# Graph stages of a four-layer graph and expert network: other engines for masks and roots, fp32 products, another order

**Trace summary.** One profiled execution on the slowest core, in us unless ns is written; L12 is line 12 of the kernel. 1 busy time (PEld: TensorE's weight loads), 2 busy tenths in 40 slices (PEclk: granted clock), 3 DMA queues, 4 the chain that ended last, 5 costly groups with the idle time before them and its releaser, 6 DMA issues.

```text
span 1296.7 us, 23196 instructions
## 1 busy us (share of the span) xinstructions
PE 755.5 (58%) x5593; PEld 500.0 (39%) x5594; DVE 929.3 (72%) x3054; ACT 530.1 (41%) x907; POOL 710.7 (55%) x638
## 2 busy tenths in 40 slices
PE   3444444534899999971663563553662097787600
PEld 2243333434455555531552452442552054343300
DVE  4378888863799999973787787696774287666515
ACT  2133333321456556532654554554552064344300
POOL 1247777776166666672234624635534457777750
PEclk9655666665899999995765766765765599999955
DMA  8823222113523222206133132132100443333129
GB/s 257 216 79 104 101 99 102 38 45 136 158 85 89 84 87 87 73 19 194 38 112 100 54 111 104 53 106 92 34 12 28 157 115 111 98 108 103 43 72 317
DMA packets 109674, 130.32 MB, mean 100 GB/s; under 512 B 25151, under 2 KB 68042, under 8 KB 109618
## 3 DMA queue, kind: packets, MB, share of 16 engines
q1 hardware_dynamic: 82994, 89.76, 22.8%
q0 software_dynamic: 18176, 35.72, 8.3%
q10 hardware_dynamic: 8448, 4.20, 1.1%
HBM read 84.44 MB, written 48.82 MB: 103 GB/s over the span
## 4 chain that ended last, share of the span: by engine, by line
DVE 23%; POOL 23%; issue 21%; PE 20%; SPq 4%; DMA 4%; ACT 3%; DVEq 1%; POOLq 1%; ACTq 0%
POOL slots L473 10%; POOL ys L505 8%; DVE stage L1278 2%; PE ps L834 2%; PE ps L836 2%; PE ps L835 2%; DVE xr L1028 2%; PE ps L845 2%; PE ps L846 2%; PE ps L847 2%; POOL adjF L456 2%; DMA stage<-ys 2%; DVE xs L1155 2%; PE ps L820 2%; DVE ix L1058 1%
## 5 line engine op out<-in xcount | busy, mean ns | idle before, releaser
L473 POOL DMA_INDIRECT slots<-rows,posi x192 | 199.3, 1038 | 234.7 <-DVE posi L1083 177.8
L505 POOL DMA_INDIRECT ys<-eb,idc x160 | 165.2, 1032 | 111.6 <-DVE eb L1232 46.8
L614 ACT ACTIVATE eb<-ps,bcur 128x512 f32<-128x512 f32 x234 | 160.5, 688 | 151.0 <-PE ps L836 148.2
L505 POOL DMA_INDIRECT ys<-upd,idc x152 | 157.3, 1035 | 56.3 <-issue 41.4
L1222 DVE TENSOR_TENSOR adjF<-eb,adjI 128x512 f16<-128x512 f32 x234 | 163.9, 701 | 8.0
L715 PE MATMUL ps<-idf,xn 128*128 128x128 f32 x128 | 35.4, 431 | 136.6 <-ACT xn L541 136.5
L1221 DVE CAST adjI<-eb 128x512 f16<-128x512 f32 x234 | 101.8, 435 | 6.5 <-ACT eb L614 6.3
L845 PE MATMUL ps<-adjI,wx 128*128 128x512 f16 x234 | 90.5, 387 | 7.0 <-DVE adjF L1222 7.0
L834 PE MATMUL ps<-xTr,wx 128*128 128x512 f16 x234 | 90.7, 388 | 1.2 <-issue 1.1
L846 PE MATMUL ps<-adjF,wx 128*128 128x512 f16 x234 | 90.3, 386 | 0.0
L835 PE MATMUL ps<-xTr,wx 128*128 128x512 f16 x234 | 90.3, 386 | 0.0
(11 more groups left out here) (192 smaller groups left out, 2090.7 us busy)
## 6 DMA issues: line engine op xcount, KB each, us to landing
adjI<-in_adj_dram SPq DMA_DIRECT2D x32, 1024.0 KB, 6.3
rows<-slots SPq DMA_DIRECT2D x78, 288.0 KB, 2.9
eb<-ys SPq DMA_DIRECT2D x32, 256.0 KB, 3.2
stage<-ys SPq DMA_DIRECT2D x32, 256.0 KB, 5.8
slots<-padr SPq DMA_DIRECT2D x18, 288.0 KB, 2.5
out_dram<-xs ACTq DMA_DIRECT2D x16, 256.0 KB, 6.0
stage<-in_L_ffn_W_dram SPq DMA_DIRECT2D x3, 1024.0 KB, 10.0
slots<-rows,posi POOLq DMA_INDIRECT x192, 2.3
```

Source lines behind the costliest of these rows:

```text
L473: nc.gpsimd.indirect_dma_start(slots[l], bass.IndirectOffsetOnAxis(ap=posi[w][:, c:c + 1], axis=0), rows[w][:, c * ROW:(c + 1) * ROW].bitc ...
L505: nc.gpsimd.indirect_dma_start(ys[l], bass.IndirectOffsetOnAxis(ap=idc[k][:, h:h + 1], axis=0), yrow[k][:, h * D:(h + 1) * D], None, bound ...
L614: nc.scalar.activation(hbuf(q), bank(q), ACT.Gelu, bias=bcur[k4][:, c:c + 1], scale=1.0 / WS).then_inc(S["gelu"], 1)
```

**Timings so far.**

| | before |
|---|---|
| median of 3 runs | 1296.51 us |
| profiled execution: its span | 1296.7 us |
| busy over the span: TensorE, VectorE, ScalarE, GpSimd | 58%, 72%, 41%, 55% |
| chain of waits, shares of the span | VectorE 23%, GpSimd 23%, issue 21%, TensorE 20% |
| stage A: start of VectorE's first product evacuation of pair 2, and of the last one of pair 7 | 92.1 us, 262.5 us |
| stage C: start of the routing normalisation of one pair and of the next | 742.9 us, 792.8 us |
| TensorE's granted clock in most of stages A and C | 0.56 to 0.70 of full |

**Reference program.**

```python
x = x + L0_gnn(layernorm(x), adj)    # relu(x@W_upd + mean over neighbours of x@W_msg + bias)
x = x + L0_ffn(layernorm(x))         # scores x@Wr+br, top 2 of 8 experts, weighted: W2 . gelu(W1 . xn)
x = x + L1_gnn(layernorm(x), adj)    # Wh = x@W.T; e = leaky_relu(s1_i + s2_j); masked softmax; elu(att @ Wh)
x = x + L1_ffn(layernorm(x))         # top 2 of 8 experts, unweighted
# adj: 16 x 512 x 512, int32 of 0 and 1
```

**Modification.** The masks move from GpSimd to ScalarE (a copy in A, a scale and offset in C). Inverse roots of the routing statistics, and those of stage A's graph layer, move from GpSimd's power to a shift and three Newton steps on VectorE; only the graph roots of C stay on GpSimd. All statistics of stage A's graph layer are taken ahead of the loop. The projections and scores use one fp32 product where a high and a low fp16 part took three, so the passes on VectorE that made the low parts go; the bias of the update is added by a TensorE product with a row of ones, and ScalarE evacuates the update. The prefix sums over the eight tiles of a pair take 9 products for 44. The order of the work on every engine is another one; in C the first projection and the transposes of the next pair are done inside the current step.

```diff
-            def masks(S, i, used, add, mult, dt):
-                for j in range(2):
-                    b = 2 * i + j
-
-                    wait_alone(pool, (S[f"adj{j}"], 16 * i + 16), (S[used], b - 1))
-                    nc.gpsimd.tensor_scalar(adjF[j][:, :].bitcast(dt), adjI[j][:, :], add, mult, ALU.add, ALU.mult
-                                            ).then_inc(S["conv"], 1)
...
-            def norm_power(S, i):
-                pool.wait_ge(S["u"], i + 1)
-                nc.gpsimd.tensor_tensor(rc[:, :], uc[:, :], mhalf[:, 0:TP], ALU.pow).then_inc(S["r"], 1)
-
-            def route_power(l, p):
-                pool.wait_ge(R[l]["u"], p + 1)
-                n = 2 * TP if l == 0 else TP
-                nc.gpsimd.tensor_tensor(rr[:, 0:n], ur[:, 0:n], mhalf[:, 0:n], ALU.pow).then_inc(R[l]["r"], 1)
...
             def body_a(i, p, w):
+                if p is not None:
+                    scatter(0, p, w)
+
+            def body_c(i, p):
                 if more(i):
-                    norm_power(A, i + 1)
-                    masks(A, i + 1, "agg", 0.0, 1.0, F16)
-                if p is not None:
-                    scatter(0, p, 0, 4, w)
-                if i is not None:
-                    route_power(0, i)
-                if p is not None:
-                    scatter(0, p, 4, K * TP, w)
-
-            def body_c(i, p):
-                if p is not None:
-                    route_power(1, p)
-                if i is not None:
-                    masks(C, i, "bias", -1.0, -NEG, BF16)
-                if p is not None:
-                    scatter(1, p, 0, TP + 1)
-                if more(i):
-                    norm_power(C, i + 1)
-                if p is not None:
-                    scatter(1, p, TP + 1, K * TP)
+                    norm_power(i + 1)
+                if p is not None:
+                    scatter(1, p)
...
+            def mask(S, b, j, n):
+
+                if S is A:
+                    wait(act, A["agg"], b - 1)
+                    act.wait_ge(A[f"adj{j}"], 16 * n + 16)
+                    nc.scalar.activation(adjF[j][:, :], adjI[j][:, :], ACT.Copy).then_inc(A["conv"], 1)
+                else:
+                    wait(act, C["sum"], b - 1)
+                    act.wait_ge(C[f"adj{j}"], 16 * n + 16)
+                    nc.scalar.activation(adjF[j][:, :].bitcast(BF16), adjI[j][:, :], ACT.Identity,
+                                         bias=off[:, 0:1], scale=-NEG).then_inc(C["conv"], 1)
...
+                v = ps[:, 2:4, :].rearrange("p k (h d) -> p (k h) d", h=2)[:, :, D:2 * D]
+                nc.scalar.activation(v3(upd[j][:, :], D), v, ACT.Copy).then_inc(A["upd"], 1)
...
-                    xh, xl = xTr[:, 2 * t * P:(2 * t + 1) * P], xTr[:, (2 * t + 1) * P:(2 * t + 2) * P]
-                    nc.tensor.matmul(o, xh, wR[l][0][:, :], start=True, stop=False)
-                    nc.tensor.matmul(o, xh, wR[l][1][:, :], start=False, stop=False)
-                    last = nc.tensor.matmul(o, xl, wR[l][0][:, :], start=False, stop=True)
+                    last = nc.tensor.matmul(ps[:, 1, t * E:(t + 1) * E], xTr[:, t * P:(t + 1) * P], wR[l][:, :],
+                                            start=True, stop=True)
...
-                for t in range(TP):
-                    o = ps[:, 1, (TP + t) * E:(TP + t + 1) * E]
-                    nc.tensor.matmul(o, low[:, P:2 * P], run[l][:, :], start=True, stop=False)
-                    for s in range(t):
-                        nc.tensor.matmul(o, low[:, P:2 * P], mk[:, s * E:(s + 1) * E], start=False, stop=False)
-                    last = nc.tensor.matmul(o, low[:, 0:P], mk[:, t * E:(t + 1) * E], start=False, stop=True)
-                last.then_inc(R[l]["pf"], 1)
+                o = TP * E
+                nc.tensor.matmul(v3(ps[:, 1, o:2 * o], E), low[:, P:2 * P],
+                                 run[l][:, :].rearrange("p (t e) -> p t e", t=1).to_broadcast([P, TP, E]), start=True, stop=False)
+                for d in range(1, TP):
+                    nc.tensor.matmul(ps[:, 1, o + d * E:2 * o], low[:, P:2 * P], mk[:, 0:(TP - d) * E], start=False, stop=False)
+                nc.tensor.matmul(ps[:, 1, o:2 * o], low[:, 0:P], mk[:, :], start=False, stop=True).then_inc(R[l]["pf"], 1)
...
-                    xh, xl = xTh[j][:, t * P:(t + 1) * P], xTl[j][:, t * P:(t + 1) * P]
-                    nc.tensor.matmul(o, xh, wA[0][:, :], start=True, stop=False)
-                    nc.tensor.matmul(o, xh, wA[1][:, :], start=False, stop=False)
-                    last = nc.tensor.matmul(o, xl, wA[0][:, :], start=False, stop=True)
+                    nc.tensor.matmul(o, xT[j][:, t * P:(t + 1) * P], wA[:, :], start=True, stop=False)
+                    last = nc.tensor.matmul(o[:, D:2 * D], one[:, :], gb[:, :], start=False, stop=True)
...
+            def rsqrt(y, v, n):
+
+                y, v = y[:, 0:n], v[:, 0:n]
+                h, g = tN[0][:, 0:n], tN[1][:, 0:n]
+                ch(nc.vector.tensor_scalar(h.bitcast(I32), v.bitcast(I32), 1, None, ALU.arith_shift_right))
+                ch(nc.vector.tensor_scalar(y.bitcast(I32), h.bitcast(I32), -1.0, float(0x5F3759DF), ALU.mult, ALU.add))
+                for _ in range(3):
+                    ch(nc.vector.scalar_tensor_tensor(g, y, -0.5, y, ALU.mult, ALU.mult))
+                    ch(nc.vector.tensor_tensor(g, g, v, ALU.mult))
+                    last = nc.vector.scalar_tensor_tensor(y, g, 1.5, y, ALU.add, ALU.mult)
+                    ch(last)
+
+            def graph_a(lo, hi):
+
+                for p in range(lo // TP, hi // TP):
+                    ch(sums_of(p * TP, range(TP)))
+                    ch(moments(mvA, 2 * p * TP))
+                var = v3(mvA[:, 2 * lo:2 * hi], 2)
+                ch(nc.vector.tensor_scalar(col(nA[:, lo:hi]), var[:, :, 1:2], EPS, None, ALU.add))
+                rsqrt(rA[:, lo:hi], nA[:, lo:hi], hi - lo)
+                nc.vector.scalar_tensor_tensor(col(nA[:, lo:hi]), var[:, :, 0:1], -1.0, col(rA[:, lo:hi]),
+                                               ALU.mult, ALU.mult).then_inc(A["nm"], 1)
...
-            def lo_part(S, i):
-                for j in range(2):
-                    b = 2 * i + j
-                    dve.wait_ge(S["hi"], b + 1)
-                    wait(dve, S["proj"], b - 1)
-                    nc.vector.tensor_tensor(xTl[j][:, :], bank((0, 6)[j]), xTh[j][:, :], ALU.subtract).then_inc(S["lo"], 1)
...
+            graph_a(NT // 4, NT)
...
-                nc.vector.tensor_tensor(v3(upd[j][:, :], D), pv[:, :, D:2 * D],
-                                        gb[:, :].rearrange("p (o d) -> p o d", o=1).to_broadcast([P, T, D]),
-                                        ALU.add).then_inc(A["upd"], 1)
...
             def body_a(i, p, w):
-                if i is not None:
-                    a_parts(2 * i, 0)
                 if p is not None:
                     if isinstance(p, int) and p == 0:
 
...
                         dve.wait_ge(W_[0]["g"], 1)
                     route_norm(0, p)
                 if i is not None:
+                    a_parts(2 * i, 0)
                     a_parts(2 * i + 1, 1)
                 if p is not None:
+                    route_choose(0, p)
                     route_rows(0, p, w)
                 if i is not None:
                     a_sum(2 * i, 0)
-                    if isinstance(i, int) and i == 1:
-                        for q in range(1, 4):
-                            dve.wait_ge(s_x[q], 16)
-                if more(i):
-                    graph_statistics(A, i + 1)
-                if p is not None:
-                    route_choose(0, p)
+                if p is not None:
+                    route_places(0, p, w)
                 if i is not None:
                     a_sum(2 * i + 1, 1)
-                if more(i):
-                    graph_shift(A, i + 1)
-                if p is not None:
-                    route_places(0, p, w)
-                if i is not None:
                     route_stats(0, i)
                 if p is not None:
                     weights_lo(0, p)
-                if more(i):
-                    lo_part(A, i + 1)
-
-            graph_shift(A, 0)
-            lo_part(A, 0)
-            pairs_by_two(dve, body_a, ch, 48)
+
+            pairs_by_two(dve, body_a, ch, 64)
...
             def body_c(i, p):
                 if p is not None:
                     route_norm(1, p)
-                if i is not None:
-                    c_sums(2 * i, 0, 0)
-                    c_sums(2 * i, 0, 1)
-                if p is not None:
+                if i is None:
+                    route_choose(1, p)
                     route_rows(1, p)
-                if i is not None:
-                    c_sums(2 * i, 0, 2)
-                    c_sums(2 * i, 0, 3)
-                    c_bias(2 * i, 0)
+                    route_places(1, p)
+                    return
+                for t in range(T):
```

(147 more changed lines are left out.)

200 lines of the change are left out of this document (98 added, 102 removed).

**Forecast.** The prediction took VectorE and GpSimd together to bound both graph stages. From 1296.5 us it took 40 for stage A and 68 for stage C, giving about 1190 us, range 1155 to 1235.

**After the run.** Run time went up by 4.9%.

| | before | after |
|---|---|---|
| median | 1297.01 us (4 runs, 1295.5 to 1297.71) | 1361.26 us (4 runs, 1355.47 to 1365.26) |
| ratio | | 1.0492, 95% interval 1.0464 to 1.052: slower |
| span of the profiled execution | 1296.7 us | 1353.6 us |
| VectorE first writes the table of experts behind A ("end of A") | 301.8 us | 348.7 us |
| from there to the same table behind C ("A to C") | 703.8 us | 714.7 us |

A step is here the mean distance between the starts of the routing normalisation on VectorE over six steps (A: 62.7 to 258.1 us before, 70.6 to 294.6 after; C: 644.7 to 942.2 before, 701.0 to 1006.4 after). Of the 56.9 us by which the profiled span grew, 46.9 lie before the end of stage A, 10.9 between the ends of A and C (the first expert stage included), and behind C the kernel is 0.9 us shorter.

What follows compares the result with a forecast made beforehand.

Steps and rivals of the forecast that it cites:

- 40 to be gained: Stage A: 6.5 us gained per pair of graphs over the six steps from pair 2 on, 40 us.
- 68 to be gained: Stage C: 8.5 us gained per pair over eight pairs, 68 us.
- VectorE loses about 7.5 us of work per pair in A: Stage A: VectorE loses 3.8 slowing, 1.4 low parts, 1.4 bias additions, 3.2 graph statistics; Newton steps add 2.2.
- the forecast's 3.8: Stage A: VectorE slowed about 3.8 us per pair while GpSimd makes two masks of 1.89 us.
- TensorE's fp32 projections and bias products add some 3 us, and 6.5 us a pair are gained: Stage A: the products add some 3 us in the serial path from projection to sum; 6.5 us per pair taken.
- The statistics ahead of the loop come out even: Start of A: statistics of 48 tiles cost about 19 us, but pair 1 waits for GpSimd until 62 us anyway.
- C gains 8.5 us a step: Stage C: slowing 3.2, root waits 5.9, low parts 1.4 go; Newton adds 2.0, ScalarE's masks some waits; 8.5 per pair.
- The rival with VectorE's block of places, rows and statistics: Stage C, follow-up theory: the 6.2 us block starves ScalarE and TensorE; spreading it cuts 50.9 to 46 to 48; no chance given.
- the 2.6 of the forecast's terms: Stage C, VectorE's work per step: slowing 3.2 and low parts 1.4 go, Newton steps add 2.0.
- its waits for GpSimd's roots, 5.9 us a step in the forecast: Stage C: VectorE's waits for two GpSimd roots, 16.8/4 + 6.7/4 = 5.9 us per pair, were to go.
- The strongest way to a slower kernel: ScalarE's masks delay exponentials and evacuations; half-clock fp32 products and statistics lengthen A 5 us a pair; C gains nothing: 1335 us, slower 0.05.

Runs made afterwards that it cites:

- The moves alone: Kernel before, its order and split fp16 products kept, with only masks on ScalarE and routing-statistics roots by Newton steps on VectorE: 1277.22 us against 1294.76.

**Why the prediction was wrong.**

The forecast was 1190 us from 1297, range 1155 to 1235; the change took 1361.26 us against 1297.01. The main cause is stage A's fp32 products: with single fp16 products in place of the fp32 projections, bias products and scores, and everything else as changed, the end of stage A came at 304.6 us instead of 348.7 (301.8 before), and the kernel took 1295.56 us. Beside it, ScalarE's and TensorE's new order in stage C took back a gain of 42.8 us: with that order alone put back, the stretch from the end of A to the end of C took 671.9 us instead of 714.7 (703.8 before). Against the forecast stage A missed by 87 us (40 to be gained, 46.9 lost) and the stretch behind it by 79 (68 to be gained, 10.9 lost).

**VectorE loses about 7.5 us of work per pair in A.** Right in kind, 1.1 us too large. Over six steps VectorE was busy 157.7 us before and 119.5 after, 26.3 and 19.9 us a step. First the kernel before, then after (TensorE, its weight loads, VectorE, ScalarE, GpSimd, granted clock, DMA):

```profile
62.70:258.10 195.40, 94.36 (x1038) 75.89 (x1039) 157.73 (x667) 68.91 (x114) 136.87 (x109) 0.60 0.26 89
70.60:294.60 224.00, 134.59 (x822) 103.87 (x822) 119.50 (x601) 90.13 (x138) 85.43 (x86) 0.68 0.23 80
```

GpSimd's masks had slowed VectorE, and they are on ScalarE now. But the forecast took the mean of 1870 ns for what most additions into xs take. In the kernel before there are two sorts: 0.69 us, and 4.1 to 4.6 us for one that falls on GpSimd's two masks, which happened once in four of the six steps.

```profile
110.18 3.76 POOL L456 TENSOR_SCALAR adjF<-adjI 128x2048 f16<-128x2048 int32 x2
110.42 4.06 DVE L1155 SCALAR_TENSOR_TENSOR xs<-upd,xs 128x512 f32 x1 [0.16 <-DVE upd L1150]
134.40 0.69 DVE L1155 SCALAR_TENSOR_TENSOR xs<-upd,xs 128x512 f32 x1
...
173.87 4.67 DVE L1065 TENSOR_TENSOR oh<-io,ixf 128x64 f32<-128x64 f32 x2
```

In the other two steps the masks met the pair of comparisons that finds the chosen experts (oh): 4.67 and 1.93 us, and 0.36 with the masks moved away. Together that is some 3.4 us a pair for the forecast's 3.8, so the sum was near although its reading was not. After the change the addition's mean is 692 ns, and with only the masks and the routing roots moved it is 693. The Trainium skill, "SBUF — State Buffer", section "Who interferes with whom", says that the two engines contend only for a port pair that they share, by an exclusive lock, and that a VectorE instruction with two SBUF inputs contends with a GpSimd instruction that reads SBUF. The trace agrees for this addition of two SBUF inputs: 4.06 us beside 3.76 us of masks, 0.69 away from them.

**TensorE's fp32 projections and bias products add some 3 us, and 6.5 us a pair are gained.** This is the step that failed, in size and in kind. The sum does not close either: 7.5 less 3 is 4.5, and nothing tells why 6.5 was taken. Before, a graph's projection was 12 fp16 products in 2.6 us, 5.1 us for the pair; here the first and the last of the twelve:

```profile
154.06 0.40 PE L765 MATMUL ps<-wA,xTh 128*128 128x256 f16 x1 [1.99 <-DVE xTl L1008]
...
156.38 0.42 PE L767 MATMUL ps<-wA,xTl 128*128 128x256 f16 x1
```

After, the first projection takes 4.2 us and the second 7.3 in some steps and 4.9 in others, so the pair 4 to 6.4 us more. The scores, which the forecast put at nothing, went from 0.6 us in a step of before (24 fp16 products, from 168.65 us) to 3.4 or 1.8. TensorE in one step of A of the kernel after (start, busy us, line):

```profile
183.70 1.97 PE L749 MATMUL ps<-idf,xr 128*128 128x128 f32 x8 [11.48 <-DVE xr L1057]
185.46 1.06 PE L781 MATMUL ps<-wA,xT 128*128 128x256 f32 x2
186.45 0.79 PE L782 MATMUL ps<-gb,one 1*128 1x128 f32 x2
...
192.80 3.58 PE L756 MATMUL ps<-wR,xTr 128*128 128x8 f32 x16
...
207.45 0.70 PE L781 MATMUL ps<-wA,xT 128*128 128x256 f32 x2 [0.25 <-ACT xT L540]
208.08 0.48 PE L782 MATMUL ps<-gb,one 1*128 1x128 f32 x2
```

A product of 256 columns and its bias take 0.63 + 0.41 us in the first projection and, in this step, 1.15 + 0.72 in the second, start to start. The difference is the clock. The next view has the two projections as stretches; the number before the DMA share is the granted clock.

```profile
185.40:192.80 7.40, 7.40 (x19) 3.90 (x17) 0.00 (x0) 0.65 (x2) 5.57 (x7) 0.50 0.17 56
207.40:211.60 4.20, 4.15 (x16) 2.36 (x16) 1.79 (x11) 4.20 (x5) 0.00 (x0) 1.00 0.05 18
```

TensorE had waited 11.5 us for the routing normalisation before the second projection, and it got 0.50 of its clock, the 1.2 GHz level; the first projection, right behind the aggregations and the graph transposes, got the 2.4 GHz level. The new order puts the normalisation, the transposes, the second projection and its evacuation one behind the other, so the longer product shows in full. VectorE's waits for the evacuated projection, 110 to 250 us (us in total, times, longest), before and after:

```profile
DVE hl L1138 <- ACT hh L575: 18.4, 8, 3.0
DVE hl L1167 <- ACT hh L579: 34.8, 4, 10.0
```

VectorE stood idle for 6.3 us of a step before and for 17.4 after: the 6.4 us of freed work became idle time, and 4.7 more came on top. With the bias product left out the step was 34.2 us instead of 37.3, with fp16 products 32.6. With every engine back in the old order and the fp32 products kept it was 35.8, so in A the order is worth 1.5 us a step and the products 4.7; the two are not independent, as both lengthen the same path. The Trainium skill, "FP8 and Floating Point Precision", section "TensorE Precision Notes", says that a true fp32 product takes four passes through the array. No run here shows the passes; in time the trace has more than four to one, 1.15 us for 256 columns at the 1.2 GHz level, weight loads included, against 0.21 for an fp16 product of the same size before at the same level.

How much the clock makes can be read inside one execution. The six steps of A of the kernel after took 35.4, 39.2, 36.0, 39.0, 35.9 and 38.4 us. In the three long ones the whole second projection ran at the 1.2 GHz level, 7.3 us; in the three short ones the clock rose after its first product, and it took 4.7 to 4.9. The second projection and the scores of a long and of a short step as stretches:

```profile
185.40:196.20 10.80, 10.80 (x34) 7.30 (x33) 0.69 (x1) 3.94 (x11) 6.41 (x7) 0.50 0.16 52
149.20:155.90 6.70, 6.70 (x34) 4.47 (x33) 0.52 (x1) 2.27 (x6) 5.13 (x6) 0.86 0.19 62
```

The same 34 records took 4.1 us longer at 0.50, and the step 3 us. Two more runs of the same instructions in A agree, 18 steps in all: 35.4 to 36.0 us where the clock rose, 38.4 to 40.2 where it did not. With six short steps the mean would be 35.8 us, so 1.5 of the 4.7 us come from the steps in which the clock stayed down, and 3.2 are there in the short steps too. From the second step on TensorE had waited 10.6 to 11.6 us ahead of the transposes in both sorts, so what decides between them stays open, and so does what a transposition and a first product at the 2.4 GHz level would give back.

**The statistics ahead of the loop come out even.** About right: they took 17 us, from 29.9 to 47.0 us, for the 19 of the forecast. The first normalisation of a routed pair came at 70.6 us instead of 62.7, but most of that is the products' again: with fp16 products and the statistics still ahead it came at 65.0, and in the kernel before with only masks and routing roots moved, and the statistics in the loop, at 65.6. So A's 46.9 us are 7.8 to this point, 28.6 in six steps and 10.4 behind them, and single fp16 products gave back 5.6, 28.3 and 10.2.

**C gains 8.5 us a step.** This failed too: the forecast put the new order of ScalarE and TensorE at nothing, and it cost 6.1 us a step. With it put back a step took 44.8 us, 4.8 below before; as changed it took 50.9. The moves alone, in the kernel before, gave 2.6. The next pair's normalisation went between the exponentials of two tiles on ScalarE. ScalarE of the kernel after, and the VectorE maximum that waits for it:

```profile
830.75 3.17 ACT L530 ACTIVATE xn<-xs,nm,rc 128x128 f32 x8
833.83 0.71 ACT L671 ACTIVATE stage<-stage,rowb 128x512 f32<-128x512 f32 x1
834.44 0.71 ACT L672 ACTIVATE stage<-stage,rowb 128x512 f32<-128x512 f32 x1
```

```profile
835.18 0.69 DVE L1313 TENSOR_TENSOR stage<-stage 128x512 f32<-128x512 f32 x1 [2.98 <-ACT stage L672]
```

Eight activations, 3.17 us, and 3.0 us of wait. VectorE's waits in 140 us of stage C, first after, then with the two engines' order put back:

```profile
DVE rowb L1318 <- PE ps L931: 14.7, 15, 2.7
DVE stage L1313 <- ACT stage L672: 9.4, 6, 3.0
DVE xs L1327 <- ACT eb L665: 5.2, 6, 1.2
DVE lg L1082 <- PE ps L756: 4.8, 3, 1.6
```

```profile
DVE rowb L1312 <- PE ps L926: 13.3, 18, 1.2
DVE xs L1321 <- ACT eb L665: 1.8, 3, 0.6
```

The waits for exponentials (9.4) and for scores (4.8) are gone, those for the ELU's exponential fell from 5.2 to 1.8 us. The scores have the clock in them too. After, the early projection leaves TensorE nothing to do at the end of the step, and it idles until the transposes of the routing:

```profile
804.39 1.97 PE L749 MATMUL ps<-idf,xr 128*128 128x128 f32 x8 [10.68 <-DVE xr L1057]
807.04 3.58 PE L756 MATMUL ps<-wR,xTr 128*128 128x8 f32 x16 [0.69 <-ACT xTr L563]
```

With the order put back, the projection stands right before them:

```profile
840.49 1.13 PE L905 MATMUL ps<-xT,wS 128*128 128x512 f32 x2
842.99 1.09 PE L744 MATMUL ps<-idf,xr 128*128 128x128 f32 x8 [1.37 <-DVE xr L1051]
845.59 1.95 PE L751 MATMUL ps<-wR,xTr 128*128 128x8 f32 x16 [1.51 <-ACT xTr L563]
```

Transposes and scores take 1.97 + 3.58 us in the one and 1.09 + 1.95 in the other; the granted clock was 0.50 from 804.3 to 810.6 us and 0.95 from 842.9 to 848.0 us. How the 6.1 us divide between ScalarE's order and TensorE's no run shows, as both were put back together. The rival with VectorE's block of places, rows and statistics is out: spread over three tiles it left the step at 51.1 us.

Even with the order put back the gain is 4.8 us and not 8.5. VectorE's work fell by 2.2 us a step, near the 2.6 of the forecast's terms, and its waits for GpSimd's roots, 5.9 us a step in the forecast, fell to 0.5; but it waited 13.3 us in these 140 us for TensorE's products (rowb), where the kernel before had 4.6. That a freed wait can come back behind another engine is what the sum left out in C as in A.

**The strongest way to a slower kernel** was named in the forecast, at 1335 us and 5%: A longer by 5 us a pair, through fp32 products at the lower clock, the statistics and the masks, and C without a gain. In its numbers it is what happened, A by 4.7 us a step and C by 1.3, and the fp32 products are its right part. The masks on ScalarE are not: moved in the kernel before they made a step of C 2.6 us shorter; and the statistics came out even. It deserved far more than its chance. The rows that told it were at hand: in both stages VectorE's busy share was at most 0.81, so the work taken from it could shorten a step only where it stood in the path.

**What to carry to other kernels.**

When work is taken from the engine with the largest busy time, follow the step's path from one end to the other and ask which engine waits there afterwards; here VectorE lost 6.4 us of work a step and gained 11 us of idle time. Look at the single instances behind a mean before pricing it: 1870 ns were 0.7 us four times and 4.2 twice. Price an fp32 product, and a bias product of one row, by the trace at the clock that its place in the order will get, not by its arithmetic. Be wary of a batch of the next step's work between two links of this step's chain on an engine that the chain comes through, even if that engine is only half busy.

**What the runs showed of the hardware.**

- An fp32 product with one row of weights (1 x 128 by 128 columns) took 0.41 us at the 2.4 GHz level and 0.72 at the 1.2 GHz level, nearly two thirds of a full one of 256 columns (0.63 and 1.15).
- Eight fp32 products of only 8 columns took 3.58 us at a granted clock of 0.50 and 1.95 at 1.00; eight of fp16 took 0.4 us at 0.50.
- The same instructions of stage A took steps of 35.4 to 36.0 us or of 38.4 to 40.2, over three runs and within one, as TensorE's clock rose early in the second projection or stayed at the 1.2 GHz level; the kernel before stayed within 31 to 34.
- An addition of two SBUF tensors on VectorE took 4.1 to 4.6 us when GpSimd made two masks (3.76 us) meanwhile, and 0.69 us otherwise.
